# An eight-layer transformer kernel: its steps ordered by a table, and fewer products without use

## What was changed

The formulas of the clock go. A table, `AT`, holds one clock value in tenths for each step of each lane (about 750 lines, of which a few stand below), and `program` places the steps in the order of the table. Lanes are cut finer: scores, exponentials, maxima and reductions are four lanes, and what one step did on several engines (the split of q and k, the power of a norm, the bias of a residual) becomes several steps with places of their own. `claim` puts the products without use right before the product that takes the bank, 70 at 30 of them in place of 446 at 67; it takes the time of a bank's drain as 6 later than the clock, and takes a bank of the maxima for other use only while no other one is out. A few waits are added that the old order made needless.

```diff
-TIME = (32.0, 42.0)
-LEAD = (7, 7)
-SECOND_AT = 16 * TIME[0] + 9.0
-START = {item: n * TIME[0] if n < 2 * B else SECOND_AT + (n - 2 * B) * TIME[1] for item, n in SLOT.items()}
-TILE_AT = [START[1, (g + 1) * NB - 1] + TIME[0] + 42.0 for g in range(GROUPS)]
-TILE_STEP = (3.5, 2.8)
-MERGE_AT, MERGE_STEP = [TILE_AT[g] + GT * TILE_STEP[g] + 12.0 for g in range(GROUPS)], (8.5, 8.5)
-LOW_AT = MERGE_AT[1] + 10.0
-LORA_AT = max(LOW_AT, START[2, 2] + TIME[1] + 2.0) + 2.0
-ROUND_AT = (START[1, B - 1] - 20.0, START[1, B - 1] + TIME[0] + 14.0)
+LAST = B - 1
...
+AT = (
+    (336, 339, 347, 352, 375, 389, 398, 401, 427, 443, 454, 459, 482, 496, 501, 509, 521, 535, 537, 548, 562, 593, 607, 609,
+     632, 650, 656, 679, 682, 710, 713, 721, 794, 797, 807, 810, 834, 837, 847, 850, 878, 889, 892, 923, 950, 981, 989, 994,
...
+    (10994, 11007, 11024, 11042, 11053, 11066, 11076, 11086, 11093, 11097, 11113, 11123, 11135, 11150, 11163, 11167, 11177,
+     11188, 11193, 11204, 11211, 11221, 11240, 11258, 11269, 11274, 11283, 11294, 11298),
+    (10986, 10996, 11008, 11023, 11031, 11035, 11044, 11055, 11060, 11073, 11084, 11095, 11110, 11125, 11132, 11137, 11155,
+     11173, 11186, 11190, 11195, 11206, 11225, 11240, 11247, 11251, 11261, 11271, 11276),
...
+    (10786, 10813, 10818, 10822),
+    (10830, 10846, 10859, 10877),
+    (10882, 10894, 10900, 10904),
+)
+
+DRAIN = 6
+
 IDLE = {
-    "turn_max": {(0, 0, 3): 2, (1, 5, 2): 20, (1, 6, 3): 8, (1, 7, 2): 5, (2, 5, 0): 3, (2, 6, 0): 3,
-        (2, 7, 0): 3, (3, 5, 0): 5},
-    "turn": {('l0f', 1): 2, ('l1f', 0): 3, ('l1f', 1): 5, ('l0f', 7): 19, ('l1f', 7): 13, ('l2a', 4): 20,
-        ('l3a', 1): 8, ('l3f', 7): 7},
-    "maxima": {(0, 3, 0): 3, (1, 2, 0): 7, (0, 4, 0): 6, (0, 5, 0): 3},
-    "output": {(0, 5, 0): 8, (3, 0, 3): 3, (3, 6, 0): 8, (3, 7, 0): 8},
-    "tile_up": {0: 9, 9: 4, 18: 7, 38: 2},
-    "project_in": {(1, 7): 16},
-    "tile_turn": {31: 17},
-    "down": {0: 3, 2: 3, 4: 3, 6: 4, 8: 3, 10: 3, 12: 3, 14: 3},
-    "values": {(3, 0, 1): 4, (2, 4, 2): 13, (2, 5, 2): 13, (2, 6, 2): 13, (2, 7, 2): 11, (3, 5, 2): 13,
-        (3, 6, 2): 13, (3, 7, 2): 15},
-    "project_out": {(2, 4): 9, (2, 5): 9, (2, 6): 9, (2, 7): 2},
-    "down_turn": {8: 5, 10: 5, 12: 5, 13: 3, 14: 5},
-    "block_turn": {(0, 3): 3, (0, 4): 4, (1, 4): 5, (1, 5): 6, (1, 6): 9, (2, 6): 8},
-    "half_turn": {(0, 0): 2, (0, 1): 2, (1, 0): 2, (1, 1): 2, (2, 0): 2, (2, 1): 2},
-    "half_out": {},
-    "half_h_turn": {},
+    ('ed', 5): 2, ('o', 2, 6, 3): 3, ('o', 3, 0, 1): 1, ('o', 3, 0, 3): 2, ('op', 1, 6): 3, ('op', 2, 2): 2, ('op', 2, 5): 2,
+    ('ot', 3, 7, 3): 2, ('s', 1, 6, 0, 0): 2, ('s', 1, 6, 1, 0): 4, ('s', 1, 7, 1, 0): 2, ('s', 2, 6, 1, 0): 1,
+    ('s', 3, 0, 0, 0): 2, ('s', 3, 0, 2, 0): 3, ('wo', 2, 2): 1, ('wo', 2, 3): 2, ('xt', 'l3f', 6): 2, ('xt', 'l3f', 7): 1,
+    ('yt', 0, 6): 2, ('yt', 0, 7, 1): 3, ('yt', 1, 0): 1, ('yt', 1, 5): 2, ('yt', 1, 6): 1, ('z', 0, 6): 6, ('z', 0, 7, 1): 3,
+    ('z', 1, 5): 2, ('z', 1, 7, 0): 3, ('z', 2, 3): 4, ('z', 2, 7, 0): 3, ('z', 2, 7, 1): 3,
 }
 
 
-def time_of(L):
-    return TIME[L // 2]
-
-
-def heads(part, half):
-
-    order = HALVES[half]
-    T, lead = TIME[half], LEAD[half]
-    for u in range(-lead, len(order) * H):
...
+def scores(part):
+    for L, b in ORDER:
+        for h in range(H):
+            yield
+            part.score(L, b, h)
+
+
+def exponents(part):
+    for L, b in ORDER:
+        for h in range(H):
+            yield
+            part.exp(L, b, h)
...
 def keys(part, L, b):
-
-    j = START[L, b] - (time_of(L) if (L, b) != (0, 0) else 1.5 * time_of(L))
-    yield j + 0.6
+    yield
     part.k_out(L, b)
-    yield j + 2.8
+    yield
     part.k_hi(L, b)
-    yield j + 2.0
+    yield
     part.k_rest(L, b)
+    yield
+    part.k_low(L, b)
+    yield
+    part.k_stack(L, b)
 
...
-def program(part, clock):
-
-    lanes = [heads(part, 0), heads(part, 1), routed(part), early(part), prepare(part)]
...
-    due = {n: (next(lane), n) for n, lane in enumerate(lanes)}
-    while due:
-        t, n = min(due.values())
-        clock[0] = t
-        later = next(lanes[n], None)
-        if later is None:
-            del due[n]
-        else:
-            due[n] = (max(t, later), n)
+    return lanes
+
+
+def program(part, clock):
+
+    lanes = lanes_of(part)
+    for lane in lanes:
+        next(lane)
+    for t, n in sorted((t, n) for n, times in enumerate(AT) for t in times):
+        clock[0] = t / 10
+        next(lanes[n], None)
...
         banks = {"s": (0, 1), "m": (2, 3), "c": (4, 5, 6, 7)}
-        bank_of, held_by, clock = {}, {}, [0.0]
+        bank_of, held_by, lent, clock = {}, {}, set(), [0.0]
         drain_at = known.get("drain_at", {})
         new_drain_at = {}
 
         def claim(pe, key, use="c"):
 
-
             def free_at(n):
                 return drain_at.get(held_by.get(n), -1e9), n
 
             among = banks[use]
-            if use == "c" and min(map(free_at, among))[0] > clock[0]:
+            if use == "c" and min(map(free_at, among))[0] > clock[0] and all(free_at(n)[0] <= clock[0] for n in lent):
                 among += banks["m"]
             bank = bank_of[key] = min(among, key=free_at)
+            lent.discard(bank)
+            if use == "c" and bank in banks["m"]:
+                lent.add(bank)
             if bank in held_by:
                 pe.wait_ge(*drained[bank].at(held_by[bank]))
             held_by[bank] = key
             drained[bank].step(key)
+            for _ in range(IDLE.get(key, 0)):
+                nc.tensor.matmul(ps[:, bank, :], ident_b[:, :], diag_s[:, :, :, :].rearrange("p l j t -> p (l j t)"), start=True,
+                                 stop=True, skip_group_check=True)
             return ps[:, bank, :]
 
...
         def tile_drained(key):
-            new_drain_at[key] = clock[0]
+            new_drain_at[key] = clock[0] + DRAIN
             return drained[bank_of[key]].sem, 1
...
+                    before = two_groups_before(L, b, hg)
+                    if h4 == 0 and before:
+                        act.wait_ge(*pv_done.at(before))
                     wait_filled(act, key)
                     nc.scalar.activation(probs[:, (hg % 2) * HPG + h4, 0:width], tile_of(key)[:, 0:width],
                                          ACT.Exp, scale=SCALE).then_inc(*tile_drained(key))
 
                 def copy_output(L, b, hg):
+                    before = two_groups_before(L, b, hg)
+                    if before:
+                        wait_filled(act, ("ot", *before))
                     act.wait_ge(*pv_done.at((L, b, hg)))
                     nc.scalar.activation(o_raw[:, hg % 2, :], tile_of(("o", L, b, hg))[:, 0:S], ACT.Copy).then_inc(
...
                     key = ("ot", L, b, hg)
                     r = side(L, b)
-                    if hg == 0:
-                        before = same_side_before(L, b)
-                        if before and before[0] < 3:
-                            wait_filled(dve, ("op", *before))
+                    before = same_side_before(L, b)
+                    if before and before[0] < 3:
...
                 def gather(i):
-                    if i % GT == 0:
-                        wait_drained(pool, ("tile_e", i // GT))
+                    wait_drained(pool, ("tile_e", i // GT))
```

More of the change, by code:

```diff
@@ L97, in same_side_before, with two_groups_before @@
     return ORDER[n] if n >= 0 else None
+def two_groups_before(L, b, hg):
+    if hg > 1:
+        return L, b, hg - 2
+    n = SLOT[L, b] - 1
+    return (*ORDER[n], hg + 2) if n >= 0 else None
 class Signal:
@@ new lines, with row_maxima, reductions @@
+DRAIN = 6
+IDLE = {
[5 rows of a table added]
+}
+def scores(part):
[8 more added lines that the diff above has]
+            part.exp(L, b, h)
+def row_maxima(part):
+    for L, b in ORDER:
+        for h in range(H):
+            yield
+            part.maxima(L, b, h)
+def reductions(part):
+    for L, b in ORDER:
+        for h in range(H):
+            yield
+            part.reduce(L, b, h)
@@ L199, in stacks, with values_first, norm @@
     part.q_out(L, b)
-    yield j + 6.4
+    yield
     part.q_hi(L, b)
-    yield j + 8.0
+    yield
     part.q_rest(L, b)
-    yield j + 8.2
+    yield
+    part.q_low(L, b)
+    yield
+    part.q_stack(L, b)
+def values_first(part, L, b):
+    yield
     part.v_out(L, b)
-    yield j + 11.8
+    yield
     part.v_take(L, b)
-def norm(part, p, b, t):
-    wait = (3.4, 5.8, 6.8) if p[1] in "01" else (5.0, 6.6, 7.6)
-    yield t
+def norm(part, p, b):
+    yield
     part.ln(p, b)
-    yield t + wait[0]
+    yield
+    part.ln_power(p, b)
+    yield
@@ L216, in norm, with add_bias @@
     part.apply(p, b)
-    yield t + wait[1]
+    yield
     part.turn(p, b)
-    yield t + wait[2]
+    yield
     part.turned(p, b)
[L223 to L233, removed]
+def add_bias(part, L, b):
+    yield
+    part.add_bias(L, b)
 def before_first(part, b):
-    j = START[0, b]
     if b > 2:
```

(346 more changed lines are left out.)

253 lines of the change are left out of this document (132 added, 121 removed), and 742 rows, old and new, of the table AT.

## The computation

```python
x = x + _L0_xattn_ref(_layernorm(x), ctx, ctx, ...)       # causal, strict
x = x + _L0_ffn_ref(_layernorm(x), weight)                # x @ sign(weight).T
x = x + _L1_xattn_ref(_layernorm(x), ctx, ctx, ...)       # causal
x = x + _L1_ffn_ref(_layernorm(x), ...)                   # 16 experts, top 2, and 2 shared ones
x = x + _L2_xattn_ref(ctx, _layernorm(x), mask, ...)      # layer norms on q, k and v
x = x + _L2_ffn_ref(_layernorm(x), ...)                   # ternary weights, 8-bit activations, 1024 wide
x = x + _L3_xattn_ref(_layernorm(x), ctx, ctx)            # no weights
x = x + _L3_ffn_ref(_layernorm(x), ...)                   # 3 blocks: linear, norm, gelu, linear, residual

scores = einsum('bhsd,bhtd->bhst', q, k) * scale          # an attention
probs = softmax(where(mask, -inf, scores))
out = einsum('bhst,bhtd->bhsd', probs, v) @ Wo + bo
```

## The kernel as it stood

| | |
|---|---|
| median of three runs | 1398.17 us (1397.73 to 1398.83) |
| span of the profiled execution | 1400.8 us |
| TensorE products, busy | 1210.6 us (86%) |
| VectorE, busy | 924.0 us (66%) |
| ScalarE, busy | 830.4 us (59%) |
| GpSimd, busy | 546.1 us (39%) |
| mean DMA rate | 100 GB/s |
| chain that ended last | TensorE 39%, VectorE 24%, ScalarE 15%, GpSimd 10%, issue 9%, DMA 2% |

### One profiled run, no edit

How to read it: one execution, slowest core, us unless ns; L and a number is a source line. 1 busy time by engine, 2 the same in 40 slices (tenths; PEclk the granted TensorE clock), 3 DMA queues, 4 the chain that set the end, 5 groups by cost and what they waited for, 6 DMA issues and landing times.

```text
span 1400.8 us, 25935 instructions
## 1 busy us (share of the span) xinstructions
PE 1210.6 (86%) x9020; PEld 842.7 (60%) x9108; DVE 924.0 (66%) x2503; ACT 830.4 (59%) x1562; POOL 546.1 (39%) x1089
## 2 busy tenths in 40 slices
PE   5988989988999989898899987798888988878887
PEld 3666667666777757665576654365554655545554
DVE  2666766664555558867467789967959677785533
ACT  4656555554565436554465655467777686777763
POOL 4222253555443275655443262133332232322224
PEclk8999999999999999999999999999999999999999
DMA  5655422224665442312566562211312012111000
GB/s 165 191 178 172 152 77 61 61 76 128 177 180 155 140 127 86 99 50 65 171 189 194 166 191 80 63 42 46 84 46 68 17 46 68 54 54 45 8 8 16
DMA packets 98351, 140.01 MB, mean 100 GB/s; under 512 B 12336, under 2 KB 79792, under 8 KB 98224
## 3 DMA queue, kind: packets, MB, share of 16 engines
q1 hardware_dynamic: 90192, 105.58, 25.3%
q0 software_dynamic: 8032, 32.78, 8.2%
HBM read 65.43 MB, written 22.54 MB: 63 GB/s over the span
## 4 chain that ended last, share of the span: by engine, by line
PE 39%; DVE 24%; ACT 15%; POOL 10%; issue 9%; DMA 2%; another core or an unknown queue 0%; SPq 0%; DVEq 0%; ACTq 0%; POOLq 0%
PE ps L946 10%; DVE neg_max L1621 4%; PE ps L1166 3%; PE ps L1069 3%; PE ps L938 3%; DVE bn L1505 3%; PE ps L988 3%; PE ps L967 3%; ACT q_st L1394 2%; ACT xn L1336 2%; ACT probs L1382 2%; POOL rstd L1931 2%; PE ps L954 2%; PE ps L1130 2%; PE ps L1173 2%
## 5 line engine op out<-in xcount | busy, mean ns | idle before, releaser
L1382 ACT ACTIVATE probs<-ps 128x384 f32<-128x384 f32 (+1 forms) x512 | 274.2, 542 | 195.4 <-PE ps L991 66.9
L1621 DVE TENSOR_REDUCE neg_max<-ps 128x2 f32<-128x512 f32 x256 | 173.4, 681 | 128.1 <-PE ps L967 68.4
L1618 DVE TENSOR_REDUCE tri<-ps 128x3 f32<-128x384 f32 x256 | 139.8, 550 | 110.8 <-PE ps L970 91.1
L1928 POOL TENSOR_SCALAR var_eps<-mv 128x2 f32<-128x2 f32 (+1 forms) x115 | 27.3, 237 | 473.1 <-DVE mv L1508 457.7
L967 PE MATMUL ps<-k_st,q_st 96*128 96x256 bf16 (+1 forms) x1024 | 184.9, 262 | 24.6 <-DVE neg_max L1621 10.5
L988 PE MATMUL ps<-q_st,k_st 104*128 104x256 bf16 (+1 forms) x1024 | 185.1, 262 | 8.7 <-ACT q_st L1394 4.3
L1394 ACT ACTIVATE q_st<-ps 8x1024 bf16<-8x1024 f32 x128 | 130.2, 1017 | 21.5 <-PE ps L1050 14.6
L1069 PE MATMUL ps<-probs,v 128*32 128x256 f32 (+1 forms) x2048 | 125.3, 362 | 12.7 <-ACT probs L1382 12.3
L967 PEld LDWEIGHTS ps<-k_st,q_st 96*128 96x128 bf16 x1024 | 98.4, 99 | 56.6 <-DVE neg_max L1621 16.5
L988 PEld LDWEIGHTS ps<-q_st,k_st 104*128 104x128 bf16 x1024 | 92.6, 99 | 60.5 <-issue 20.8
L931 PE MATMUL ps<-diag_s,ident_b 128*128 128x512 bf16 x407 | 102.1, 386 | 22.7 <-DVE ring L1832 6.5
(11 more groups left out here) (273 smaller groups left out, 2708.9 us busy)
## 6 DMA issues: line engine op xcount, KB each, us to landing
k_st<-parts SPq DMA_DIRECT2D x192, 128.0 KB
q_st<-parts SPq DMA_DIRECT2D x192, 128.0 KB
x_rows<-wo SPq DMA_DIRECT2D x10, 768.0 KB, 5.6
ctx_t<-in_ctx_t SPq DMA_DIRECT2D x16, 256.0 KB, 3.0
ring<-x_rows SPq DMA_DIRECT2D x31, 128.0 KB
y_rows<-ring SPq DMA_DIRECT2D x31, 128.0 KB
xn_t<-x_rows SPq DMA_DIRECT2D x31, 128.0 KB
y_rows<-vec SPq DMA_DIRECT2D x31, 128.0 KB
```

The costliest lines, as they stand in the source:

```text
L1382: nc.scalar.activation(probs[:, (hg % 2) * HPG + h4, 0:width], tile_of(key)[:, 0:width], ACT.Exp, scale=SCALE).then_inc(*tile_drained(key))
L1618: V.tensor_reduce(tri[:, hg, h4, :], tile_of(key)[:, 0:3 * P].rearrange("p (j t) -> p j t", t=P), AX.X, ALU.max, negate=True).then_inc(*ti ...
L1621: V.tensor_reduce(neg_max[:, hg, h4, :], tile_of(key).rearrange("p (j t) -> p j t", j=SJ), AX.X, ALU.max, negate=True).then_inc(*tile_drai ...
```

## A guess before measuring

TensorE was taken to bound the kernel by waiting in program order, not by being full. Of 292 us without useful product, about 255 lie in the body; recovering half, some 127, from 1398 gives 1271 us, between 1215 and 1350.

## Measured

New time over old: 0.8906, so faster.

The changed kernel takes 1245.36 us (median of 4 runs, 1241.03 to 1249.05) against 1398.5 us in the same comparison: 0.8906 of the time, with an interval of 0.8881 to 0.8932. The predicted 1271 us lies 26 us above it, and the range held it.

A forecast was written before the change was run, and what follows sets the result against it.

The forecast's parts named there:

- waits in a fixed order: Whole kernel: TensorE bounds as an engine waiting in program order, not a full one; busy 1210.6 of 1400.8 us.
- 292 us of the old span without useful product: TensorE over the profiled 1400.8 us: 190 us idle and 102 us filler, not all of which can come back.
- The three kinds of wait that were named: TensorE's longest sums of waits, for ScalarE results at most 1.3 to 3.0 us late; other ready steps could stand before them.
- the body: The span without its first 50 and last 80 us; about 255 us without useful product, half expected back.
- the ends: First 50 and last 80 us: 17.6 us of idle TensorE each, single-dependency chains with little else to run.
- The half: Share of the body's about 255 us expected back, some 127 us, since departures from a fixed table become waits.
- most of their time lies in waits: The 70 remaining fillers on TensorE cost about 18 us, most of it in waits anyway.
- The danger that was named, a falling clock: With 376 fewer fillers, mean clock 0.85: useful work 1304 us, some 120 us waits, near 1424 us; slower's chance 0.12.

## Review

### Why the time came out as it did, and where the prediction fell short

**The main cause is the order of the steps.** With the same instructions, the same 70 products without use and the same rule for banks, the old order takes 1460.18 us and the new one 1222.29 us (the old one with what was split placed together again, the new one with it apart). Of the 238.5 us between the two profiled spans, 152.9 us are idle TensorE, 249.2 against 96.3 us. The rest is busy time that a higher granted clock shortened, a mean of 0.989 against 0.916: busy time times clock is nearly the same in both, 1106 us in the old order and 1110 in the new. The instructions of an engine run in the order in which they were placed. The Trainium skill, "PSUM — Partial Sum Buffer", section "Engine vs sequencer instructions", says that the queues of ScalarE, VectorE and GpSimd are strictly first in, first out and that products start in program order; these two runs fit it: the same instructions, placed otherwise, leave TensorE idle for 153 us less.

**That the kernel is bound by waits in a fixed order, and not by a full engine, held.** The forecast said that steps that were ready could stand ahead of those that wait, and counted 292 us of the old span without useful product, 190.2 idle and 102.1 of products without use. After the change it is 140.8 us (118.9 and 21.9), and useful products take 1106.5 us, where they took 1108.5. The three kinds of wait that were named, transposes after a normalisation, transposes after a copy and value products after an exponential, went from 47.4 to 14.2 us.

**The size was short: the share that a table can win back.** Half of the waste in the body was forecast to return, 127 us, and nothing at the ends. Measured: the body went from 257 to 117 us, so 140 returned, 54%, and the ends gave 11 (from 35.2 to 23.9 us idle). Together that is 151 of the 153 us between the spans. Of the 26 us by which 1271 missed 1245.36, some 13 are the larger share in the body, 11 the ends, which the forecast put at nothing, and 2 useful work. The half was an assumption with no row behind it, and that it came near is in part luck: it pools two unlike shares, as 80 of the 102 us of products without use went and 71 of the 190 us of idle.

**Whether products without use lie in waits depends on the order.** The forecast said of the 70 that most of their time lies in waits; that held, as the kernel without any of them took 1253.24 us and was not faster. It did not say what the other 376 do. In the old order, with the bank rule of before and 70 of them in place of 446, the kernel took 62 us more than before (1460.18 against 1398.5 us; the waits that the change adds are in it too, and no run took them out). In the new order the 446 cost 70 us (1315.1 against 1245.36 us): they take 87 us more of TensorE and only 13.5 us of idle goes. So the change's 153 us can be read in two steps: 83 us from the order, its finer steps and its bank rule with all 446 in place, and 70 us from dropping most of them, which the old order could not have paid for. The kernel before read 1398.5, 1401.51 and 1399.41 us in the three comparisons, so each of these differences is uncertain by some 3 us.

**The danger that was named, a falling clock, was real, and the new order mostly disarmed it.** The forecast was that with 376 products fewer the clock might fall to a mean of 0.85 and the time go to 1424 us. Its sum divided the 1108 us of useful work by 0.85 as if they had been measured at full clock; they were measured at 0.981, so 0.85 makes them 1279 us, and with the 120 us of waits 1399, no slower than before. In the old order the fall was smaller, to a mean of 0.916, and the loss larger, 1460.18 us, because idle TensorE is 249.2 us there and not 120. In the stretch from 1210 to 1310 us of that run, the third row below, TensorE is busy for 74.84 of 100 us at a granted clock of 0.91, so part of the stretch ran at the lower of its two levels, 1.2 GHz instead of 2.4; in the 10 us from 1300 it is busy for 4.94 us, at 0.66.

In the new order the mean clock is 0.979, and 0.981 was the value before, but two stretches still fall: 450 to 550 us to 0.91 and 750 to 850 us to 0.92. More of these products do not raise it there: the mean is 0.969 with 446, 0.979 with 70 and 0.966 with none. The kernel with none takes 1253.24 us, 8 us more than with the 70, and the intervals of the two overlap only at their ends. The Trainium skill, "TensorE: Matmul & The Clock Gate", section "HAM oscillation — how this bites in real kernels", tells of waits for transfers between bursts of products that put the array back to the lower clock each time. The trace of the old order with 70 fits it in direction, with 249.2 us of idle and 0.916 over its span against 190.2 us and 0.981 before, though its longest sums of waits are for ScalarE and not for transfers.

The windows of the old order with 70 products without use (us, busy us and instructions of TensorE, its weight loads, VectorE, ScalarE, GpSimd; granted clock, DMA share, GB/s):

```profile
850.00:950.00 100.00, 74.97 (x514) 44.29 (x513) 89.00 (x203) 52.80 (x89) 31.59 (x53) 0.91 0.33 98
950.00:1050.00 100.00, 84.39 (x574) 55.05 (x572) 73.52 (x185) 68.12 (x113) 31.76 (x67) 0.91 0.16 46
...
1210.00:1310.00 100.00, 74.84 (x556) 47.77 (x553) 67.94 (x167) 69.68 (x110) 24.08 (x45) 0.91 0.15 43
```

**Two parts of the change were passed over.** The forecast named the finer steps but gave them no price. Placed together again in the same table they cost 41 us (1285.89 us): products of the row maxima wait 37.5 us for results of VectorE where they waited 16.5, and about half of the loss is busy time at a lower clock, 0.958 against 0.979. It did not speak of the new bank rule at all, which costs 23 us: with the rule of before the new order takes 1222.29 us, and idle ahead of the products of the row maxima falls from 37.4 to 9.8 us.

What stays open: which steps' places bring the most, and which half of the bank rule costs the 23 us. The begins of the items alone, taken from the table with all other distances as before, made the old order slower, 1554.47 against 1460.18 us, so the gain is not in the pace by itself; apart from joining the finer steps, no run moved single kinds of steps.

### What to carry to other kernels

Count as waste what the bounding engine spends idle plus what it spends on products without use, and look at whether waits are many and short with other work ready; here a new order won back half of it, 151 of 292 us, though no engine had less useful work. What products without use are worth depends on the waits around them: leaving out 376 of them cost some 60 us in the old order (with the few added waits) and saved 70 us in the new one, where the last 70 are worth some 6 to 8 us, perhaps none. So settle them anew after each reordering. Undo the parts of a large change one by one even when it wins, as one of them, the bank rule, was costing 23 us.

### What was not expected

Taking 376 of 446 products without use out of an order full of waits, with the few waits that the change adds, made the kernel slower by 4.3% (1.0392 to 1.0466 as a ratio), with as much busy time of TensorE as with them: 1207.8 us with 70 and 1210.6 us with 446, since the useful products ran at a granted clock of 0.916 and not 0.981. And items that last as the better plan has them, with the other steps left at their old distances, cost 94 us more than items of even length, with idle TensorE at 330.7 us and a granted clock of 0.905.
